# Edge attention over 50,000 nodes: buckets of 104 nodes in place of 98, and up to six crowded buckets computed again at the end

## The edit

A bucket holds 104 nodes, so 481 are filled; 241 pairs are worked through. A bucket may now hold up to 144 edges: 128 in its slots, and up to 16 more in a list of surplus edges, which VectorE squeezes in four further loops. Buckets with more than 128 edges are flagged, and the numbers of up to eight of them are found. Behind the pairs stand six further steps, always carried out: each takes one crowded bucket (bucket 0 where there are fewer), gathers its slots and its surplus, sums both into the same output, and stores the bucket anew. With more than six crowded buckets, or over 144 edges in one, the general path runs.

```diff
-BUCKET = 98
+BUCKET = 104
...
-    NB = 512
-    NP = NB // 2
+    FILLED = -(-N // BUCKET)
+    MAIN = (FILLED + 1) // 2
+    NB = 2 * MAIN
+    EXTRA = 6
+    NP = MAIN + EXTRA
     FIELDS = 4
+    COLS = 128 * FIELDS
+    MORE = 16
...
-    LOOPS = NP // DEEP
+    TOP = MAIN // DEEP - 1
...
                     dve.wait_ge(st_last, 1)
                     dve.wait_ge(st_count, FIELDS)
+                    dve.tensor_scalar(t_flag[:], t_count[:], float(SLOTS), None, ALU.is_gt).then_inc(st_flag, 1)
                     dve.tensor_reduce(t_most[:], t_count[:], AX_X, ALU.max).then_inc(st_bad, 1)
+                    dve.wait_ge(s_idf, 1)
+                    dve.wait_ge(st_flag, 1)
+                    dve.tensor_tensor(t_id[:], t_flag[:], id_f[:], ALU.mult).then_inc(st_flag, 1)
+                    dve.tensor_reduce(t_many[:], t_flag[:], AX_X, ALU.add).then_inc(st_many, 1)
                     dve.wait_ge(st_bad, 1)
-                    dve.tensor_scalar(t_full[:], t_most[:], float(SLOTS), None, ALU.is_gt).then_inc(st_bad, 1)
+                    dve.tensor_scalar(t_full[:], t_most[:], float(SLOTS + MORE), None, ALU.is_gt).then_inc(st_bad, 1)
+                    dve.wait_ge(st_flag, 2)
+                    dve.tensor_reduce(t_far[:], t_id[:], AX_X, ALU.max).then_inc(st_flag, 1)
                     dve.wait_ge(st_bad, 2)
-                    dve.scalar_tensor_tensor(t_bad[:], t_last[:], 0.0, t_full[:], ALU.is_gt,
+                    dve.scalar_tensor_tensor(t_any[:], t_last[:], 0.0, t_full[:], ALU.is_gt,
                                              ALU.max).then_inc(st_bad, 1)
+                    dve.wait_ge(st_flag, 3)
+                    dve.wait_ge(st_bad, 3)
+                    dve.scalar_tensor_tensor(t_bad[:], t_far[:], FILLED - 0.5, t_any[:], ALU.is_gt,
+                                             ALU.max).then_inc(st_bad, 1)
+                    dve.wait_ge(st_many, 1)
+                    dve.wait_ge(st_bad, 4)
+                    dve.scalar_tensor_tensor(t_sum[:], t_bad[:], 1000.0, t_many[:], ALU.mult,
+                                             ALU.add).then_inc(st_bad, 1)
                 if r == ROUNDS - 3:
                     dve.wait_ge(st_badsum, 1)
-                    dve.tensor_scalar(over_i[:], p_rank[0:1, 0:1], 0.0, None, ALU.is_gt).then_inc(s_over, 1)
+                    dve.tensor_scalar(over_i[:], p_rank[0:1, 0:1], EXTRA + 0.5, None, ALU.is_gt).then_inc(s_over, 1)
 
         def table_tensor(pe):
-            pe.wait_ge(st_bad, 3)
-            pe.matmul(p_rank[:, 0:1], all_ones[:], t_bad[:], start=True, stop=True).then_inc(st_badsum, 1)
+            pe.wait_ge(st_flag, 2)
+            for f in range(FIELDS):
+                pe.matmul(p_rank[0:1, 512 + 128 * f:640 + 128 * f], t_id[:, f:f + 1], ident[:], start=True, stop=True)
+            pe.wait_ge(st_bad, 5)
+            pe.matmul(p_rank[:, 0:1], all_ones[:], t_sum[:], start=True, stop=True).then_inc(st_badsum, 1)
...
-            edges = [1, *(edge for edge, _ in pauses), LOOPS - 1]
+            edges = [1, *(edge for edge, _ in pauses), TOP]
             for n, (lo, hi) in enumerate(zip(edges, edges[1:])):
                 if n:
                     pauses[n - 1][1](n)
                 with eng.Fori(lo, hi) as m:
                     for b in range(DEEP):
                         step(m, b)
-            for k in range(NP - DEEP, last):
+            for k in range(DEEP * TOP, last):
                 step(k // DEEP, k % DEEP)
 
         def two_buckets(dram, k):
             return dram[bass.ds(k * 2 * BUCKET, 2 * BUCKET)].rearrange("(j n) d -> n j d", j=2)
 
+        def extra(k):
+            return isinstance(k, int) and k >= MAIN
+
+        def uses(b, count):
+            return len(range(b, count, DEEP))
+
+        def crowded(eng, i):
+
+            return eng.value_load(ids_i[0:1, i:i + 1], min_val=0, max_val=FILLED - 2)
+
         def attend_sync(sp):
+            def one_bucket(dram, k):
+                if k == MAIN:
+                    sp.wait_ge(s_ids, 2)
+                return dram[bass.ds(crowded(sp, k - MAIN) * BUCKET, BUCKET)]
+
             def step(m, b):
                 mq, bq, kq = later(m, b, 5, DEEP)
                 if there(kq, NP):
                     need(sp, sa_qe, kq - DEEP + 1)
-                    sp.dma_start(a_q[:, bq], two_buckets(q_dram, kq)).then_inc(sa_q[bq], 16)
+                    if extra(kq):
+                        sp.dma_start(a_q[:, bq, 0], one_bucket(q_dram, kq)).then_inc(sa_q[bq], 16)
+                    else:
+                        sp.dma_start(a_q[:, bq], two_buckets(q_dram, kq)).then_inc(sa_q[bq], 16)
                 mx, bx, kx = later(m, b, 2, DEEP)
                 if there(kx, NP):
                     need(sp, sa_out, kx - DEEP + 1)
-                    if isinstance(kx, int) and kx == NP - 1:
-                        sp.dma_start(a_x[0:TAIL, bx, 0, :], x[N - TAIL:N]).then_inc(sa_x[bx], 16)
+                    if extra(kx):
+                        sp.dma_start(a_x[:, bx, 0], one_bucket(x, kx)).then_inc(sa_x[bx], 16)
+                    elif isinstance(kx, int) and kx == MAIN - 1:
+                        sp.dma_start(a_x[0:TAIL, bx, 0], x[N - TAIL:N]).then_inc(sa_x[bx], 16)
                     else:
                         sp.dma_start(a_x[:, bx], two_buckets(x, kx)).then_inc(sa_x[bx], 16)
                 mo, bo, ko = later(m, b, -2, DEEP)
                 if there(ko, NP):
                     sp.wait_ge(sa_out, ko + 1)
-                    if isinstance(ko, int) and ko == NP - 1:
-                        sp.dma_start(out[N - TAIL:N], a_out[0:TAIL, bo, 0, :]).then_inc(sa_store[bo], 16)
+                    if extra(ko):
+                        if ko == MAIN:
+                            for n in range(DEEP):
+                                sp.wait_ge(sa_store[n], 16 * uses(n, MAIN))
+                        sp.dma_start(one_bucket(out, ko), a_out[:, bo, 0]).then_inc(sa_store[bo], 16)
+                    elif isinstance(ko, int) and ko == MAIN - 1:
+                        sp.dma_start(out[N - TAIL:N], a_out[0:TAIL, bo, 0]).then_inc(sa_store[bo], 16)
                     else:
                         sp.dma_start(two_buckets(out, ko), a_out[:, bo]).then_inc(sa_store[bo], 16)
             attend(sp, step, first=-5, last=NP + 2)
             for b in range(DEEP):
-                sp.wait_ge(sa_store[b], 16 * (NP // DEEP))
+                sp.wait_ge(sa_store[b], 16 * uses(b, NP))
 
...
                 for j in range(2):
-                    if isinstance(k, int) and 2 * k + j >= FILLED:
-                        continue
...
+            def columns_more():
+
+                for f in range(FIELDS):
+                    dve.wait_ge(s_slotT, FIELDS + f + 1)
+                    dve.tensor_copy(more_i[:, 128 * f:128 * f + 128], p_slots[1][0:MORE]).then_inc(s_pay, 1)
+                dve.wait_ge(s_pay, 2 * FIELDS)
+                dve.wait_ge(s_morezero, 2)
+                dve.tensor_scalar(dst_more[0:MORE], more_i[:], 7, None, ALU.logical_shift_right).then_inc(s_more, 1)
+                dve.tensor_scalar(more_at[:], more_i[:], 127, None, ALU.bitwise_and).then_inc(s_moreplace, 1)
+                dve.wait_ge(s_moreplace, 1)
+                dve.tensor_copy(place_more[0:MORE], more_at[:]).then_inc(s_moreplace, 1)
+
+            def squeeze_more(f, b):
+
+                source = t_row[:, f] if f else t_left[:]
+                if b % 4 == 0:
+                    dve.max(t_top[:], source).then_inc(st_top, 1)
+                elif b % 4 == 1:
+                    dve.match_replace(source, t_top[:], source, 0.0).then_inc(st_left, 1)
+                    dve.tensor_copy(t_more[:, f, 2 * b - 2:2 * b + 6], t_top[:]).then_inc(st_more, 1)
+
+            def crowded_buckets():
+
+                dve.wait_ge(st_line, 1)
+                dve.max(t_ids[:], t_line[:]).then_inc(s_ids, 1)
+                dve.wait_ge(s_ids, 1)
+                dve.tensor_scalar(ids_i[:], t_ids[:], -1.0, 0.0, ALU.add, ALU.max).then_inc(s_ids, 1)
+
...
                 now, before_ = there(k, NP), there(kp, NP)
+                sums = 1 if extra(kp) else 2
                 heads = "p j (h d) -> p (j h) d"
                 if now:
                     dve.wait_ge(sa_kv, k + 1)
                 p_prev = p_sum[0:BUCKET, 0:2 * W].rearrange("p (j w) -> p j w", j=2)
                 mo, bo, ko = later(m, b, -2, DEEP)
                 if there(ko, NP):
+                    many = 1 if extra(ko) else 2
                     dve.wait_ge(sa_x[bo], 16 * mo + 16)
                     need(dve, sa_store[bo], 16 * mo)
                     dve.wait_ge(sa_mean, ko + 1)
-                    dve.tensor_tensor(a_out[:, bo], a_mean[:, c], a_x[:, bo], ALU.add).then_inc(sa_out, 1)
+                    if isinstance(ko, int) and ko == MAIN - 1:
+                        dve.tensor_tensor(a_out[0:TAIL, bo, 0], a_mean[0:TAIL, c, 0], a_x[0:TAIL, bo, 0],
+                                          ALU.add).then_inc(sa_out, 1)
```

(127 more changed lines are left out.)

## The program it belongs to

```python
# x [50000, 128] f32; src, dst [50000] int32 (sorted by dst); qW, kW, vW [128, 128] f32; 4 heads of 32
h = maximum(layernorm(x), 0)
q = h[src] @ qW;  k = h[dst] @ kW;  v = h[dst] @ vW      # per edge, split in 4 heads
att = exp(clip(sum(q * k, per head), -10, 10))
norm = segment_sum(att, src)[src]
out = x + segment_sum(att / (norm + 1e-8) * v, src)
```

## The kernel as it stood

| | |
|---|---|
| time, median of 3 runs | 963.84 us (962.52 to 965.04) |
| the profiled execution's own time; its span | 963.9 us; 962.2 us |
| busy share of the span | PE 90%, PEld 76%, DVE 92%, ACT 84%, POOL 70% |
| granted TensorE clock, mean | 0.985 |
| first gather, last gather's issue (POOL) | 300.5 us, 946.9 us |

### Profiler output for the unedited kernel

The page is one execution under the profiler, slowest core; times in us unless marked ns, Lnnn a source line. Parts: engine busy times, 40 slices in busy tenths (PEclk is TensorE's granted clock), DMA queues, the critical chain, the costliest instruction groups (busy, mean ns, idle before and its releaser), DMA issues.

```text
span 962.2 us, 26821 instructions
## 1 busy us (share of the span) xinstructions
PE 865.5 (90%) x6056; PEld 732.8 (76%) x6056; DVE 889.6 (92%) x3111; ACT 804.2 (84%) x2450; POOL 668.8 (70%) x964
## 2 busy tenths in 40 slices
PE   4999999999965999998999999999999999999997
PEld 1677777777754888877888878888887888888886
DVE  8999999999988899999999989999999888888887
ACT  2999999999993888888888888888888888888885
POOL 3766666666623777777777777777777777777772
PEclk9999999999995999999999999999999999999998
DMA  3788888888853566666666666666666666666663
GB/s 116 245 295 291 285 298 284 295 288 292 297 216 117 143 177 174 168 169 173 170 172 167 165 172 170 168 171 168 171 170 166 181 173 175 172 173 174 171 176 95
DMA packets 199471, 188.60 MB, mean 196 GB/s; under 512 B 21585, under 2 KB 172489, under 8 KB 199415
## 3 DMA queue, kind: packets, MB, share of 16 engines
q1 hardware_dynamic: 183063, 154.43, 51.9%
q0 software_dynamic: 16352, 33.52, 14.6%
HBM read 110.98 MB, written 76.89 MB: 195 GB/s over the span
## 4 chain that ended last, share of the span: by engine, by line
issue 29%; POOL 23%; PE 22%; DVE 10%; ACT 9%; DMA 5%; POOLq 0%; ACTq 0%; DVEq 0%
POOL a_h L920 23%; PE p_q L785 7%; PE p_rank L741 6%; DMA a_h<-h_rows,a_idx 5%; ACT n_h L705 3%; ACT n_q L694 3%; PE p_hT L773 2%; PE p_tab L762 2%; PE p_rank L1103 1%; ACT a_off L1043 1%; ACT n_hT L689 1%; DVE t_left L844 1%; PE p_q L1076 1%; DVE t_slots L841 1%; PE p_tab L1094 1%
## 5 line engine op out<-in xcount | busy, mean ns | idle before, releaser
L920 POOL DMA_INDIRECT a_h<-h_rows,a_idx x495 | 475.7, 961 | 150.9 <-issue 143.5
L1037 ACT ACTIVATE a_T<-p_tab 128x512 f32<-128x512 f32 x256 | 152.8, 597 | 64.9 <-PE p_tab L1097 53.9
L1076 PEld LDWEIGHTS p_q<-a_res,a_hot 128*98 128x98 f32 x1024 | 139.4, 165 | 35.2 <-DVE a_mean L991 9.7
L1076 PE MATMUL p_q<-a_res,a_hot 128*98 128x132 f32 x1024 | 159.2, 278 | 7.7 <-DVE a_res L997 5.5
L1043 ACT ACTIVATE a_off<-iota_f,place_col 128x98 f32<-128x98 f32 x512 | 161.9, 367 | 4.8 <-DVE place_col L938 4.8
L705 ACT ACTIVATE n_h<-n_x,n_bias,n_rstd 128x128 f32<-128x128 f32 (+1 forms) x392 | 160.3, 481 | 0.4 <-POOL n_bias L594 0.4
L1086 PE MATMUL p_hT<-a_q,a_T 98*128 98x128 f32 x1024 | 157.2, 276 | 0.7 <-ACT a_T L1037 0.7
L1094 PE MATMUL p_tab<-ident,a_h 128*128 128x128 f32 x512 | 104.8, 286 | 45.6 <-DMA a_h<-h_rows,a_idx 33.3
L1086 PEld LDWEIGHTS p_hT<-a_q,a_T 98*128 98x128 f32 x1024 | 136.1, 192 | 1.6 <-ACT a_T L1037 1.1
L1103 PE MATMUL p_rank<-kv_w,a_T 128*128 128x256 f32 x512 | 132.6, 382 | 0.0
L1103 PE MATMUL p_tab<-kv_w,a_T 128*128 128x256 f32 x512 | 131.7, 380 | 0.0
(11 more groups left out here) (124 smaller groups left out, 1541.2 us busy)
## 6 DMA issues: line engine op xcount, KB each, us to landing
a_q<-q_rows SPq DMA_DIRECT2D x256, 98.0 KB
a_x<-in_x SPq DMA_DIRECT2D x255, 98.0 KB
out<-a_out SPq DMA_DIRECT2D x255, 98.0 KB
n_x<-in_x SPq DMA_DIRECT2D x48, 512.0 KB, 4.2
h_rows<-n_h SPq DMA_DIRECT2D x48, 512.0 KB, 5.0
q_rows<-n_q SPq DMA_DIRECT2D x48, 512.0 KB, 5.7
a_h<-h_rows,a_idx POOLq DMA_INDIRECT x495
n_x<-in_x SPq DMA_DIRECT2D x1, 384.0 KB
```

Of the source, the lines that this page charges most:

```text
L920: pool.indirect_dma_start(a_h[:, b, j, :], None, h_dram, bass.IndirectOffsetOnAxis(ap=columns_now[:, at + j:at + j + 1], axis=0)).then_inc ...
L1037: act.activation(a_T[:, bh % 2].rearrange("p a b -> p (a b)"), p_aT[bh % 2][:], ACT.Relu).then_inc(sa_Tc, 1)
L1076: last = pe.matmul(p_sum[0:BUCKET, j * W:(j + 1) * W], a_hot[:, bp, j, :], a_res[:, c, j, :], start=True, stop=True)
```

## Forecast, written ahead of the run

The prediction took GpSimd's gathers, 2.50 us a pair, to set the pace from about 300 us on. Its terms, -21.3 + 1.2 + 1.6 + 1 + 3 = -14.5 us, gave 949 us, range 943 to 956 us.

## Timing with the edit

New time over old: 0.9842, so faster.

| | before | after |
|---|---|---|
| time, median of 4 runs | 964.12 us (962.52 to 965.04) | 948.56 us (946.71 to 951.08) |
| profiled execution; its span | 963.9; 962.2 us | 948.2; 946.5 us |
| first gather starts | 300.5 us | 301.0 us |
| last gather starts | 945.97 us | 929.01 us |
| last output computed; end of the span | 960.4; 962.2 us | 942.0; 946.5 us |

The ratio is 0.9842, with a 95% interval of 0.9815 to 0.9869: 15.6 us less. The general path did not run: the trace holds 494 gathers of the second stage. No gather is missing from the trace of the kernel before either: 495 are listed with `a_idx`, and the first 16, whose indices come from `dst_col`, stand in a group of their own, 511 in all. Counted from the input, 5 of the 481 buckets hold more than 128 edges, the fullest 131.

A forecast was written before the change was run, and what follows sets the result against it.

The forecast's parts named there:

- 85% to 95% busy: From about 300 us to the end, VectorE, TensorE and ScalarE follow GpSimd closely but have slack.
- The gain, 17 gathers at 1.25 us, 21.3 us: Second stage: 511 gathers become 494, which takes 21.3 us off GpSimd's path.
- The wider bucket costs little: In the steps: VectorE's columns stay, ScalarE's one-hots grow by 6 columns, for which it has room; no time was charged.
- Six small operations before the first gather, +1.2 us: Added on VectorE while GpSimd waits 21.2 us for VectorE's table: about +1.2 us.
- Four more loops with squeezing, +1.6 us: In the second stage, 32 pairs take 2.55 us instead of 2.50 us: +1.6 us.
- the block for the surplus lists, +1 us: Stops TensorE and VectorE for an estimated 5 us, mostly made up by indices written some three pairs ahead: +1 us.
- The six further steps, +3 us: At the end: register loads on ScalarE and SyncE, first extra store waiting for all others, ScalarE slack 0.35 us: +3 us.
- The sum: All terms over the whole kernel: -21.3 + 1.2 + 1.6 + 1 + 3 = -14.5 us.
- More than six crowded buckets: Over six buckets exceed 128 edges, so the serial general path runs, ending at 1830 us at the earliest; chance of slower 0.06.

## Review

### Why the prediction was right

The forecast was 949 us and the time is 948.56 us. The main cause is the number of gathers. GpSimd issues one every 1.25 us, and that sets the pace of the second stage: with one gather more in every eighth step, 30 in all, the kernel took 982.3 us in place of 948.6 us, while TensorE, VectorE and ScalarE each did 5 to 6% less work per microsecond. The change issues 494 gathers instead of 511. In the profiles of all eight kernels, with 482 to 524 gathers, the time from the first gather to the last is 1.249 to 1.253 us for each interval, once the extra time of the long gathers (those over 0.99 us, counted from 0.945 us) is taken off. The prediction read VectorE, TensorE and ScalarE as 85% to 95% busy; ScalarE was at 83% from 400 to 500 us, which only adds to its slack.

- **The gain, 17 gathers at 1.25 us, 21.3 us.** Right. Without any surplus work the kernel issues 482 gathers and took 926.96 us; the stretch from first to last gather was 36.2 us shorter than before for 29 gathers, 1.25 us each.
- **The wider bucket costs little.** Right. In that same kernel, with 104 nodes a bucket, the mean gather took 945 ns once no squeezing ran, as at 98 nodes (945 ns in the kernel before from 850 to 915 us).
- **Six small operations before the first gather, +1.2 us.** The size was nearly right for VectorE: its squeezing of the first slots went from 20.0 us (277.8 to 297.8) to 21.1 us. The squeezing began 0.5 us earlier, so the first gather came 0.5 us later, at 301.0 us.
- **Four more loops with squeezing, +1.6 us, and the block for the surplus lists, +1 us.** Together 2.6 us forecast; from the 353rd gather on 2.5 us were lost by the traces, and 2.2 us came back when both were left out. Nearly all of it is extra time of long gathers: until the block at 822 us nine of them, 1.6 us, and from there on six, 0.9 us; the kernel before has two, 0.3 us, from its 353rd gather on. The block stopped VectorE's steps from 822.0 to 826.1 us, and TensorE with them, but held up no gather: the gap before each stayed at 0.30 to 0.32 us, as the indices were there for some steps ahead. The granted clock stayed at 1.00, and from 830 to 860 us TensorE, catching up, was busy 29.2 of 30 us.
- **The six further steps, +3 us.** The sign was right, but the size is over twice what was measured, and the place was another. The prediction put it on ScalarE's slack of 0.35 us a step. ScalarE's 12 register loads took 0.28 us each, and TensorE still turned the last gathered rows 4.25 us after the last gather's start, as before (4.27 us). The cost was SyncE's: 18 loads of 0.60 us by the median, three for each bucket, put its last stores 1.5 us apart and the last one 2.4 us behind its data. With 6 loads the last store came at once, though its kernel kept the wait of the first of these stores for all earlier ones. VectorE's sums and means of one bucket instead of two are shorter (0.29 us in place of 0.42 us), so of the 2.4 us only 1.3 us are left between the last gather and the end. Both parts together are this term's measured value: +1.3 us net where +3 us stood.
- **The sum.** -21.3 + 0.5 + 1.3 + 2.5 + 1.3 = -15.7 us, against -14.5 us forecast. The 1.3 us in the first 352 intervals was in no term. It is the same number of gathers in both kernels, and within the 445.3 to 449.9 us that this part took in the profiles of the kernels with two gathers a step; 0.7 us of it is extra time of long gathers. So the sum came within 1.2 us partly by luck: an unforecast +1.3 us stood against +3 us that came out at +1.3 us and +1.2 us that came out at +0.5 us.
- **More than six crowded buckets.** The strongest way to a slower time did not come: the input has five.

The Trainium skill, in "DMA: Bandwidth & Descriptors", section "Latency and other measured facts", gives about 600 ns as the least that a `tensor_load` takes. Here both engines go below it: SyncE's loads took 600 ns by the median but 433 ns at the shortest, and ScalarE's 276 to 548 ns with a median of 284 ns. The measurement decides.

### What to carry to other kernels

Find the one engine whose issue rate is constant in the steady part, and count its instructions: here 17 gathers were worth 21 us, and every other term under 3 us, less than the 4.6 us by which the same 353 gathers differed from profile to profile. A cheap operation in a gap does not test an engine; add one more of the instruction that paces it. Where rare cases are moved behind the loop, their loads into registers belong ahead of the last stores, and once each.

### What the runs showed of the hardware

- **The gap behind a gather is not lost.** A memset of 0.14 us (128x32, f32) on GpSimd behind every second gather, with a wait for the previous one, left the gathers at 1.24 to 1.25 us and the kernel at 946.4 us.
- **A gather is held when it starts just behind the start of VectorE's `a_out`.** `a_out` adds two tiles of SBUF, and the step's other operations on two tensors read one from PSUM. In the kernel before, from 320 us on, 48 of 495 gathers started at most 0.23 us after the start of an `a_out`, and each of them took over 0.99 us; none of the other 447 did. From 400 to 700 us it was 40 of 234 gathers, with 6.8 us over 0.945 us in all, and none of the 40 ran beside a MAX8 or MATCH_REPLACE8. In the changed kernel 61 of the 63 gathers with such a start were long, and one of the other 415, in the block that turns the surplus lists into indices. The later behind the start of `a_out`, the shorter the hold: the two figures, distance and duration, add up to 1.22 to 1.25 us each time, as if the gather got under way only some 0.29 us after the start of `a_out`. Three of them in the kernel before, at 0.09, 0.19 and 0.03 us:

```profile
499.20 0.42 DVE L975 TENSOR_TENSOR a_out<-a_mean,a_x 98x256 f32<-98x256 f32 x1
499.29 1.15 POOL L920 DMA_INDIRECT a_h<-h_rows,a_idx  x1 [0.30 <-issue]
...
506.80 0.42 DVE L975 TENSOR_TENSOR a_out<-a_mean,a_x 98x256 f32<-98x256 f32 x1
506.99 1.05 POOL L920 DMA_INDIRECT a_h<-h_rows,a_idx  x1 [0.30 <-issue]
...
517.24 0.41 DVE L975 TENSOR_TENSOR a_out<-a_mean,a_x 98x256 f32<-98x256 f32 x1
517.27 1.20 POOL L920 DMA_INDIRECT a_h<-h_rows,a_idx  x1 [0.30 <-issue]
```

From 760 to 930 us, with no squeezing, `a_out` ran beside 68 of 136 gathers, but only one of them had such a start, and only that one was long. That the squeezing shifts VectorE's steps against the gathers, and so brings more of these starts about, fits this; no run moved the two against each other on purpose. The Trainium skill, in "GPSIMD Engine Reference", section "Specifications", says that GpSimd's interface to SBUF is shared with VectorE, with contention where a VectorE instruction has two inputs in SBUF. The trace agrees for gathers that start right behind `a_out`, and shows that one which is already under way when `a_out` starts is not slowed (at most 0.99 us in all 447 others).

- **A register load is dearer on SyncE.** The same load from the same tile took 600 ns on SyncE (18 loads) and 284 ns on ScalarE (12 loads) by the median; with only 6 loads on SyncE their median was 825 ns, ScalarE's again 284 ns.
